# Seven row scatters a step instead of eight, six row buffers, and five early shared batches

**Profile.** One profiled execution on the slowest core, in us unless ns is written; L12 is line 12 of the kernel. 1 busy time (PEld: TensorE's weight loads), 2 busy tenths in 40 slices (PEclk: granted clock), 3 DMA queues, 4 the chain that ended last, 5 costly groups with the idle time before them and its releaser, 6 DMA issues.

```text
span 806.3 us, 15857 instructions
## 1 busy us (share of the span) xinstructions
PE 669.0 (83%) x4587; PEld 574.5 (71%) x4587; DVE 486.3 (60%) x1683; ACT 383.9 (48%) x974; POOL 459.4 (57%) x483
## 2 busy tenths in 40 slices
PE   5785665767645899999989999999999999999950
PEld 2342433333325789999889989999989998888850
DVE  4999696897987744444444444444444433667674
ACT  3674446665654534444333434444434433555543
POOL 3247878888886743666565555666656652323243
PEclk9988677899986999999999999999999999999995
DMA  9218535141211355222777685212462201343343
GB/s 268 58 53 291 159 139 184 49 167 57 80 67 64 117 179 220 54 59 53 269 280 264 225 296 176 56 53 59 138 216 59 61 21 67 114 134 107 97 137 93
DMA packets 84387, 105.62 MB, mean 131 GB/s; under 512 B 16343, under 2 KB 66283, under 8 KB 80890
## 3 DMA queue, kind: packets, MB, share of 16 engines
q1 hardware_dynamic: 65184, 51.58, 20.9%
q0 software_dynamic: 19136, 53.56, 19.2%
q10 hardware_dynamic: 26, 0.01, 0.0%
HBM read 126.78 MB, written 38.99 MB: 206 GB/s over the span
## 4 chain that ended last, share of the span: by engine, by line
PE 55%; POOL 13%; DVE 12%; issue 10%; DMA 6%; ACT 3%; SPq 0%; POOLq 0%; ACTq 0%; DVEq 0%
PE bank L936 14%; PE bank L818 11%; PE bank L819 10%; PE bank L820 10%; POOL xs_rows L540 8%; PE bank L835 6%; DMA wb<-expert_weights,wcol 6%; POOL rstd L521 3%; PE bank L953 2%; POOL rstd L556 1%; DVE st L994 1%; PE bank L853 1%; POOL ys_rows L592 1%; PE bank L854 1%; DVE st L1206 1%
## 5 line engine op out<-in xcount | busy, mean ns | idle before, releaser
L592 POOL DMA_INDIRECT ys_rows<-raw,yrow x142 | 141.5, 997 | 135.0 <-ACT raw L761 109.3
L818 PE MATMUL bank<-xsTh,wb 128*128 128x256 f32 x568 | 167.8, 295 | 11.2 <-DMA wb<-expert_weights,wcol 9.9
L540 POOL DMA_INDIRECT xs_rows<-xf,idx x128 | 137.0, 1070 | 43.5 <-issue 38.0
L819 PE MATMUL bank<-xsTl,wb 128*128 128x256 f32 x568 | 160.9, 283 | 0.0
L820 PE MATMUL bank<-xsTh,wb 128*128 128x256 f32 x568 | 160.6, 283 | 0.0
L745 ACT ACTIVATE xT<-bank 128x512 f32<-128x512 f32 x142 | 85.1, 599 | 73.6 <-PE bank L820 68.3
L818 PEld LDWEIGHTS bank<-xsTh,wb 128*128 128x128 f32 x568 | 108.2, 191 | 13.9 <-issue 13.8
L820 PEld LDWEIGHTS bank<-xsTh,wb 128*128 128x128 f32 x568 | 108.3, 191 | 0.0
L819 PEld LDWEIGHTS bank<-xsTl,wb 128*128 128x128 f32 x568 | 108.1, 190 | 0.0
L521 POOL TENSOR_TENSOR rstd<-veps,mhalf 128x4 f32<-128x4 f32 (+2 forms) x39 | 52.5, 1347 | 80.9 <-DVE nmean L1378 60.5
L761 ACT ACTIVATE raw<-bank,ygate 128x128 f32<-128x128 f32 x142 | 44.4, 364 | 113.6 <-PE bank L936 113.6
(11 more groups left out here) (164 smaller groups left out, 1292.6 us busy)
## 6 DMA issues: line engine op xcount, KB each, us to landing
xf<-xs_rows SPq DMA_DIRECT2D x71, 132.0 KB, 2.3
expert_weights<-wb SPq DMA_DIRECT2D x8, 1024.0 KB
stage<-ys_rows SPq DMA_DIRECT2D x16, 512.0 KB, 3.9
x_all<-in_L_attn_x_dram SPq DMA_DIRECT2D x16, 256.0 KB, 5.3
stage<-in_L_ffn_w_e_dram SPq DMA_DIRECT2D x4, 1024.0 KB, 7.1
xfT_batches<-xfT SPq DMA_DIRECT2D x16, 256.0 KB, 2.1
fxT<-xfT_batches SPq DMA_DIRECT2D x16, 256.0 KB, 2.7
out_dram<-y SPq DMA_DIRECT2D x16, 256.0 KB, 2.5
```

The source lines that it names most:

```text
L540: pool.indirect_dma_start(xs_d[:, :], bass.IndirectOffsetOnAxis(ap=idx[:, q, k * J + j:k * J + j + 1], axis=0), xf[:, q, j, :], None).then ...
L592: pool.indirect_dma_start(ys_d[:, :], bass.IndirectOffsetOnAxis(ap=yrow[:, at, j:j + 1], axis=0), ys[:, at % 2, j * D:(j + 1) * D], None, ...
L818: p.matmul(dst, ll, rh, start=True, stop=False)
L819: p.matmul(dst, lh, rl, start=False, stop=False)
```

**Old kernel.**

| what | value |
|---|---|
| median time of 3 runs | 807.09 us (804.29 to 808.34) |
| the profiled execution's own time | 809.37 us |
| its span in the profile | 806.3 us |
| TensorE (PE) matmuls busy | 669.0 us (83%) |
| VectorE (DVE) busy | 486.3 us (60%) |
| GpSimd (POOL) busy | 459.4 us (57%) |
| ScalarE (ACT) busy | 383.9 us (48%) |
| scatters of rows (L540, 128 of them) busy | 137.0 us, 1070 ns each |
| GpSimd's idle time just before them | 43.5 us, of it 38.0 us "issue" |

**Reference program.**

```python
x = x + layernorm(attn(layernorm(x)))            # x: (16, 512, 128)
f = layernorm(x)
probs = softmax(f @ gate_W.T)                    # 8 experts
top_v, top_i = top_k(probs, 2)
routed = sum over the 2 chosen: top_v * ((silu(f @ w1_e) * (f @ w3_e)) @ w2_e)
shared = mean over 8 of:        (silu(f @ w1_s) * (f @ w3_s)) @ w2_s
x = x + layernorm(0.5 * shared + 0.5 * routed)
```

**Modification.** GpSimd numbers the 128 scatters through. In each step from the sixth on it issues seven of them, four ahead of the root of the third norm and three behind it, and those that are left after the last step. The normalised rows and their indices get six buffers instead of four. The shared experts compute five batches ahead of the expert loop instead of four, and seven results are kept instead of six.

```diff
-    EARLY, KEPT = 4, 6
+    EARLY, KEPT = 5, 7
+    ROWS_KEPT, PER_STEP = 6, 7
...
-        xf = sb("xf", [P, 4, J, XW])
+        xf = sb("xf", [P, ROWS_KEPT, J, XW])
...
-        idx = sb("idx", [P, 4, SEL * J], I32)
+        idx = sb("idx", [P, ROWS_KEPT, SEL * J], I32)
...
-            for q in range(4):
-                sp.wait_ge(scattered[q], NB // 4 * SEL * J * 16)
+            for q in range(ROWS_KEPT):
+                sp.wait_ge(scattered[q], (NB - 1 - q) // ROWS_KEPT * SEL * J * 16 + SEL * J * 16)
...
+            def scatter(start, stop):
+
+                for n in range(start, min(stop, NB * SEL * J)):
+                    b, kj = n // (SEL * J), n % (SEL * J)
+                    if kj == 0:
+                        pool.wait_ge(idx_ready, b + 1)
+                        pool.sem_inc(pool_passed, 1)
+                    pool.indirect_dma_start(
+                        xs_d[:, :], bass.IndirectOffsetOnAxis(ap=idx[:, b % ROWS_KEPT, kj:kj + 1], axis=0),
+                        xf[:, b % ROWS_KEPT, kj % J, :], None).then_inc(scattered[b % ROWS_KEPT], 16)
+
             def step(t, q4, _):
                 par = q4 % 2
...
-                if within(d, NB):
-                    pool.wait_ge(idx_ready, d + 1)
-                    pool.sem_inc(pool_passed, 1)
-                    scatter(0, (q4 - 2) % 4)
+                b, r = t - 3, t - 4
+
+                if t >= 6:
+                    start = PER_STEP * (t - 6)
+                    scatter(start, start + 4)
                 if within(r, NB):
                     rsqrt(Own(pool, own["pool3"], 1, r, pool_passed), ln3_stats, r + 1,
                           veps3[:, par, :], nmean1[:, r * J:(r + 1) * J], rstd3[:, par, :], nbias3[:, par, :], ln3_rstd, J)
-                if within(d, NB):
-                    scatter(1, (q4 - 2) % 4)
+                if t >= 6:
+                    scatter(start + 4, start + PER_STEP)
                 if within(b, NB):
                     pool.wait_ge(ln2_stats, b + 1)
...
-            pipeline(pool, NB, 6, step, turn=4, head=NB)
+            pipeline(pool, NB, 5, step, turn=4, head=NB)
+            scatter(PER_STEP * (NB + 5 - 6), NB * SEL * J)
```

More of the change, by code:

```diff
@@ L33 @@
 LOWEST = -3.0e38
-CONSTS = 25
+CONSTS = 27
 SLOT = 256
@@ L289, in build @@
         x_in, w13_in = [sem(f"x_in{n}") for n in range(len(GROUPS))], [sem(f"w13_in{n}") for n in range(5)]
-        xfT_out, scattered, residual_done = sem2("xfT_out"), [sem(f"scattered{n}") for n in range(4)], sem("residual_done")
+        xfT_out, scattered, residual_done = sem2("xfT_out"), [sem(f"scattered{n}") for n in range(ROWS_KEPT)], sem("residual_done")
         hi_ready, lo_ready = sem("hi_ready"), sem("lo_ready")
@@ L505, in _ @@
             numbers(pidx[:, :], [[0, 1]], per_partition=1)
-            for q in range(4):
-                numbers(xf[:, q, :, D], [[2 * P, J]], base=2 * T * (q - 4), per_partition=2)
+            for q in range(ROWS_KEPT):
+                numbers(xf[:, q, :, D], [[2 * P, J]], base=2 * T * (q - ROWS_KEPT), per_partition=2)
             pool.wait_ge(consts0, 2)
@@ L688, in step @@
                 if within(r, NB):
-                    wait_turns(act, scattered, SEL * J * 16, r, q4)
+                    wait_turns(act, scattered, SEL * J * 16, r, r % ROWS_KEPT)
                     act.wait_ge(ln3_rstd, r + 1)
                     act.sem_inc(act_passed, 1)
-                    norm(lambda j: xf[:, q4, j, 0:D], xcols(r), rstd3[:, par, :], nbias3[:, par, :])\
+                    norm(lambda j: xf[:, r % ROWS_KEPT, j, 0:D], xcols(r), rstd3[:, par, :], nbias3[:, par, :])\
                         .then_inc(xf_ready, 1)
@@ L863, in step @@
                     for j in range(J):
-                        last = p.transpose(ps_xfT[:, j * P:(j + 1) * P], xf[:, (q4 - 1) % 4, j, 0:D], ident[:, :])
+                        last = p.transpose(ps_xfT[:, j * P:(j + 1) * P], xf[:, c % ROWS_KEPT, j, 0:D], ident[:, :])
                     last.then_inc(xfT_psum, 1)
@@ L1048, in step @@
             def step(t, q4, _):
-                par, c4 = q4 % 2, (q4 - 1) % 4
+                par, c4 = q4 % 2, (t - 5) % ROWS_KEPT
                 m, b, r, c = t - 2, t - 3, t - 4, t - 5
@@ L1163, in p_gates @@
                     place.did(v.tensor_reduce(zsum[:, :], expl[:, cp, :].rearrange("p (j e) -> p j e", e=E), AX_X, ALU.add))
-                    place.did(v.tensor_scalar(xf[:, c4, :, D], xf[:, c4, :, D], float(4 * 2 * T), None, ALU.add))
+                    place.did(v.tensor_scalar(xf[:, c4, :, D], xf[:, c4, :, D], float(ROWS_KEPT * 2 * T), None, ALU.add))
                 def p_sums():
```

**Forecast.** The prediction took GpSimd and VectorE to set the first stage's step in turns. It summed 807.1 + 4.0 (later expert loop) - 6.1 (shorter end) = 805.0 us, between 799 and 812.

**Effect.** Faster: a run takes 1.3% less time than it did.

The changed kernel takes 795.56 us (median of 4 runs, 793.3 to 797.5) beside 807.28 us before (4 runs, 804.29 to 808.34). The ratio is 0.987, with a 95% interval of 0.9839 to 0.9901. The profiled spans are 795.5 us and 806.3 us.

What follows compares the result with a forecast made beforehand.

Steps and rivals of the forecast that it cites:

- the shortening of the stage: First stage: one scatter fewer saves VectorE's 1.18 us wait in eight or so steps, 9.4 us in all.
- Thirteen more scatters behind the last root: After the first stage: 33 scatters remain instead of 20, 13 x 1.26 = 16.4 us more.
- The last scatter 7.0 us later: Tail of scatters: 16.4 - 9.4 = 7.0 us later, so the first slot's rows are in by about 306.1 us.
- The fifth early batch: TensorE before the expert loop: 9.2 us of work fills the 9.4 us won, leaving it ready at about 302 us.
- The expert loop 4.0 us later: Start of the expert loop: rows at 306.1 us against 302.1 us before, about 4.0 us later.
- The end 6.1 us shorter: TensorE's last stage loses a batch, 9.2 us; one more combination batch costs about 3.06 us; 6.1 us remain.
- No time for the additional row buffers: First stage: the extra row buffers only let the scatters lag and get no time of their own.
- The forecast's way to be slower: First stage: VectorE's loop through other engines wins only some 4 us; kernel about 810.5 us or more; slower given 0.23.

**Why the prediction was wrong.**

The main cause of the outcome is that GpSimd's scatters held up nearly every step of the first stage: with one scatter a step moved behind the stage, its end (GpSimd's last reciprocal root for the third norm) came at 241.5 us instead of 261.3 us, 19.8 us earlier. When eight a step were put back and all else of the change kept, the last root came at 258.9 us and the kernel took 809.3 us instead of 795.6 us.

The step that failed is the shortening of the stage. The prediction took 9.4 us: eight steps that GpSimd holds up, each shorter by the 1.18 us that VectorE waited for the attention rows in one steady step, "and no more, since VectorE is otherwise full". Measured were 19.6 us. From the root of the third norm in the first step with scatters, at 62 us, to the last such root lie thirteen steps, and the change takes one scatter out of each. Their lengths, from root to root in GpSimd's timelines, in us:

| step | 1 | 2 | 3 | 4 | 5 | 6 | 7 | 8 | 9 | 10 | 11 | 12 | 13 |
|---|---|---|---|---|---|---|---|---|---|---|---|---|---|
| before | 21.9 | 15.6 | 21.3 | 13.7 | 14.4 | 14.2 | 14.4 | 14.0 | 13.2 | 13.2 | 13.2 | 14.7 | 15.3 |
| after | 20.7 | 13.7 | 20.1 | 11.9 | 13.2 | 13.2 | 13.2 | 12.0 | 12.0 | 12.0 | 12.3 | 13.5 | 11.9 |

Two things were wrong with the 9.4 us. The first is the count. Before the change GpSimd waited for no other engine, beyond gaps of 0.3 us, in nine of the thirteen steps (all but 1, 3, 12 and 13), so "eight or so" was nearly right for those; they became 12.6 us shorter. But the four others, taken at nothing, became shorter too, by 7.0 us together. GpSimd's scatters in the whole stretch, by windows (length, busy, instructions), and those of its waits there that changed most (who for whom, total us, times, longest), before and after:

```profile
62.05:261.31 199.26, 112.13 (x104) 0.83 0.37 124
POOL xs_rows L540 <- issue: 31.4, 101, 0.6
POOL rstd L521 <- DVE nmean L1003: 5.6, 2, 2.9
POOL xs_rows L540 <- DVE idx L1195: 2.7, 2, 2.4
```

```profile
61.78:241.48 179.70, 98.58 (x91) 0.86 0.38 130
POOL xs_rows L542 <- issue: 26.1, 89, 0.5
POOL rstd L522 <- DVE nmean L1009: 8.1, 2, 4.1
```

The scatters' work fell by 13.55 us and the gaps before them by 5.3 us. In step 13 GpSimd had waited 2.4 us for the indices of the newest batch, which the scatters, now behind by some rows, no longer need at that place. Against that, its wait for VectorE in steps 1 and 3, ahead of a root that serves four batches, grew by 2.5 us. With 0.9 us less of its other work that makes the 19.6 us. In those two steps VectorE set the pace up to that root, and the missing scatter itself won nothing. They became 1.2 us shorter each all the same, because the four scatters behind the root took 4.6 instead of 5.8 us; why was not followed.

The second is the price, read from one wait of VectorE in one step. For that steady step it was nearly right (1.18 us, and the step became 1.25 us shorter), but VectorE was not otherwise full: it lost time at several places. Its waits in the same two stretches, before:

```profile
DVE x_all L1199 <- ACT an L723: 13.0, 7, 3.2
DVE wb L1246 <- ACT wb L717: 6.9, 2, 3.5
DVE rank L1174 <- PE bank L912: 3.5, 1, 3.5
DVE fxTl L1034 <- ACT fxTh L642: 2.3, 1, 2.3
```

After:

```profile
DVE wb L1252 <- ACT wb L723: 4.2, 2, 2.1
DVE rank L1180 <- PE bank L918: 2.4, 1, 2.4
DVE fxTl L1040 <- ACT fxTh L648: 1.0, 1, 1.0
DVE x_all L1205 <- ACT an L729: 0.7, 2, 0.4
```

The wait for the attention rows went from 13.0 to 0.7 us, with single waits of up to 3.2 us, and the three others (for ScalarE's copies of weights and activations and for a product of TensorE) shrank by 5.1 us together, without a change in that code. These 17.4 us, and 2.1 us of work that VectorE did outside the shorter stretch (165.49 to 163.37 us), account for the 19.6 us but for 0.1.

Point by point, the rest of the sum:

- Thirteen more scatters behind the last root, 16.4 us: right, that stretch went from 27.8 to 44.3 us.
- The last scatter 7.0 us later and the first rows at 306.1 us: wrong, by the same step. 16.4 - 19.8 gives 3.4 us earlier, and that is where the last scatter came; the rows were in another 2.3 us earlier, at 293.4 us.
- The fifth early batch, 9.2 us, leaves TensorE ready at about 302 us again: its cost was right, but TensorE was ready at 295.3 us. Of the 19.8 us that the last root won, 16.0 us reached TensorE (6.8 us and the batch's 9.2 us); where the other 3.8 us went was not followed. With four early batches TensorE waited 7.3 us for the rows, so the batch fills a wait that the tail of scatters makes.
- The expert loop 4.0 us later, because the rows would set its start: wrong, it began 6.8 us earlier, and TensorE's early batches set its start, since the rows were in 1.9 us before TensorE was ready. This term is 10.8 us off and holds the whole miss of 9.4 us; the loop, 1.6 us longer, and the end go the other way.
- The end 6.1 us shorter: right in kind and near in size, 9.3 - 3.7 = 5.6 us. The additional batch of the combination costs 3.7 us, not 3.1 us: the interval of 3.06 us that the forecast took was the shortest between two sums.
- No time for the additional row buffers: right, with four buffers instead of six the kernel took 794.1 us.
- The forecast's way to be slower, a loop through VectorE, TensorE, ScalarE and GpSimd nearly as long as the old step: it did not show. The steady step came down from 13.2 to 12.0 us. With six scatters a step it stayed at 12.0 us while GpSimd waited 1.1 us in it; VectorE was busy 11.45 us of those 12.0 us and showed no wait. So VectorE's own work is the next limit of a steady step, and seven is where both engines are about equally long.

**What to carry to other kernels.**

An engine that issues many small transfers and shows, over most steps of a stage, no waits but those put down to "issue" is likely to set that stage, even if another engine has the larger busy time. The price of one transfer is then its work plus its gap (1.26 us here) in nearly every step, and not the wait of one neighbour in one step: twelve of the thirteen steps became 0.9 to 2.0 us shorter for one scatter fewer. Work that has only to be done by the end of a stage can be spread so that each step is as long as the next engine's own work, and no thinner: with six scatters a step instead of seven the last root came 1.7 us earlier, but the last scatter ended 14.3 us later. Where such a tail makes another engine wait, work of a later stage that is already possible fits there.

**What the runs showed of the hardware.**

The engine with the larger busy time was not the one that set the step. The windows of two steady steps, before (204.82 to 218.06 us) and after (191.79 to 203.78 us), with VectorE's busy time third and GpSimd's fifth:

```profile
204.82:218.06 13.24, 8.83 (x45) 4.95 (x45) 11.51 (x42) 8.16 (x27) 10.62 (x12) 1.00 0.20 65
```

```profile
191.79:203.78 11.99, 9.96 (x54) 6.26 (x54) 11.44 (x42) 9.81 (x30) 9.84 (x11) 1.00 0.24 73
```

Before, GpSimd is busy 10.62 us of 13.24 us and VectorE 11.51 us; yet taking 1.26 us from GpSimd shortened the step by 1.25 us. The gaps of 0.30 us between scatters are part of GpSimd's time and are not counted as busy. The Trainium skill's page "Perfetto Trace Analysis", section "Identifying the Most-Contended Engine", says to take occupancy, the time spent executing slices, and to optimize the engine with the highest first. By the busy times above the engine to work on would have been VectorE; here the measurement decides, and it was GpSimd.

A scatter of 128 rows held GpSimd for 0.96 us in the median (up to 1.95 us beside other work) and a gap of 0.30 us, although the data are moved by the DMA engines. The Trainium skill's "GPSIMD Engine Reference", section "4. When to use GPSIMD", says that for a DMA issued through it a pair of GpSimd's cores generates the descriptors; the traces agree in so far as the time stands on GpSimd.

The expert loop, whose code none of these kernels changed, had lengths between 361.0 us (four early batches, 293.35 to 654.35 us) and 365.7 us (six scatters a step, 308.84 to 674.50 us) in the profiled executions. The 1.6 us by which it was longer after the change are within that spread, and no cause was looked for.
